# A six-layer graph network on one core: how far ScalarE runs ahead of its output in SAGE3, and VectorE's order in SAGE1 and SAGE2

**Profile.** How to read it: one execution, slowest core, us unless ns; L and a number is a source line. 1 busy time by engine, 2 the same in 40 slices (tenths; PEclk the granted TensorE clock), 3 DMA queues, 4 the chain that set the end, 5 groups by cost and what they waited for, 6 DMA issues and landing times.

```text
span 4741.2 us, 130343 instructions
## 1 busy us (share of the span) xinstructions
PE 3878.4 (82%) x25907; PEld 3179.6 (67%) x25907; DVE 3914.1 (83%) x10417; ACT 3352.6 (71%) x9803; POOL 2491.9 (53%) x2380
## 2 busy tenths in 40 slices
PE   0056668999989999988888888599998999888888
PEld 0011117999979999966666666477776777766666
DVE  6999998888878888877877887677886778788888
ACT  0046768899979998967777777577776777666666
POOL 2000005666656666644444444277776777677776
PEclk9995558999999999999999998799999999999999
DMA  2047665666656666657777777678886888799998
GB/s 64 0 155 224 219 225 185 202 201 201 201 164 201 202 202 200 201 174 239 243 238 238 236 236 233 205 243 249 252 248 210 249 248 251 226 296 315 315 312 284
DMA packets 594773, 1041.47 MB, mean 220 GB/s; under 512 B 127956, under 2 KB 129684, under 8 KB 594699
## 3 DMA queue, kind: packets, MB, share of 16 engines
q1 hardware_dynamic: 518283, 883.84, 56.0%
q0 software_dynamic: 76416, 156.83, 14.0%
HBM read 628.11 MB, written 412.67 MB: 220 GB/s over the span
## 4 chain that ended last, share of the span: by engine, by line
DVE 26%; PE 21%; issue 20%; ACT 11%; DVEq 8%; DMA 7%; POOL 3%; ACTq 2%; SPq 1%; POOLq 0%
PE bank L1551 8%; DVE ring L1301 5%; DVEq L1275 4%; DVE bn L1173 4%; DMA slot_rows<-h_b,idx_four 4%; ACT part L677 3%; PE bank L1558 3%; POOL slot_rows L627 3%; DMA slot_rows<-h_a,idx_four 3%; PE bank L1567 3%; DVE onehot L1261 3%; ACT result L701 2%; DVE xt_sb L1037 2%; ACT ring L738 2%; PE bank L1583 2%
## 5 line engine op out<-in xcount | busy, mean ns | idle before, releaser
L627 POOL DMA_INDIRECT slot_rows<-h_a,idx_four x1176 | 1221.9, 1039 | 1612.4 <-issue 1124.6
L627 POOL DMA_INDIRECT slot_rows<-h_b,idx_four x1176 | 1244.6, 1058 | 589.1 <-issue 511.7
L1301 DVE TENSOR_TENSOR ring<-ring,bank 128x368 f32 x2352 | 1250.5, 532 | 294.6 <-ACT ring L738 90.8
L677 ACT ACTIVATE part<-bank,inv_deg 128x128 f32<-128x128 f32 x2352 | 675.0, 376 | 312.1 <-PE bank L1558 288.1
L1261 DVE TENSOR_SCALAR onehot<-cst,slot_place 128x368 fp32r<-128x368 f32 x2352 | 887.6, 419 | 6.9 <-issue 3.7
L1583 PE MATMUL bank<-cst,x_rows 128*128 128x128 f32 x4704 | 719.5, 277 | 85.7 <-DMA x_rows<-h_b 60.1
L1565 PE MATMUL bank<-onehot,slot_hi 128*128 128x368 f32 x1960 | 738.3, 377 | 19.3 <-issue 9.7
L738 ACT COPY ring<-bank 128x512 f32<-128x512 f32 x1176 | 719.2, 612 | 40.0 <-PE bank L1583 40.0
L1551 PEld LDWEIGHTS bank<-w_l,ring 128*128 128x128 f32 x4704 | 622.4, 196 | 127.3 <-issue 91.9
L1551 PE MATMUL bank<-w_l,ring 128*128 128x128 f32 x4704 | 644.2, 281 | 51.2 <-DVE ring L1313 30.3
L1551 PE MATMUL bank<-w_g,ring 128*128 128x128 f32 x4704 | 686.0, 289 | 0.0
(11 more groups left out here) (172 smaller groups left out, 4627.4 us busy)
## 6 DMA issues: line engine op xcount, KB each, us to landing
h_a<-result SPq DMA_DIRECT2D x588, 256.0 KB
x_rows<-h_a SPq DMA_DIRECT2D x588, 256.0 KB
h_b<-result SPq DMA_DIRECT2D x588, 256.0 KB
x_rows<-h_b SPq DMA_DIRECT2D x588, 256.0 KB
res_rows<-x SPq DMA_DIRECT2D x198, 256.0 KB
res_rows<-residual SPq DMA_DIRECT2D x196, 256.0 KB
out<-result SPq DMA_DIRECT2D x195, 256.0 KB
keys<-x SPq DMA_DIRECT2D x192, 256.0 KB, 3.9
```

The source lines that it names most:

```text
L627: pool.indirect_dma_start(slot_rows[k][:, j, :], None, H_IN[ph][:, :], bass.IndirectOffsetOnAxis(ap=idx_four[r // UN][:, k * PAIR + j:k * ...
L677: last_op = act.activation(part[k][:, at], prod[k % 2][:, at], ACT.Copy, scale=factor[:, bass.ds(b * RPP + i, 1)])
L1301: return dve.tensor_tensor(at, at, slot_banks(ph, k)[j][:, 0:WIN].rearrange("d (i p) -> d i p", i=RPP), ALU.add)
```

**Starting point.**

| | before |
|---|---|
| time, median | 4744.53 us |
| profiled execution: time, span | 4742.96 us, 4741.2 us |
| mean granted TensorE clock | 0.926 of full speed |
| SAGE2, 1600 to 1800 us: PE, DVE, ACT busy | 196.19, 169.12, 180.81 us; 61 ring copies |
| SAGE3, 2400 to 2600 us: PE, DVE, ACT busy | 162.86, 160.26, 148.77 us; 40 ring copies |
| SAGE3, 2400 to 2600 us: granted clock | 0.91 |
| VectorE's cuts of the biases | start at 105.29 us, last one at 117.52 us for 0.22 us |

**Computes.**

```python
def sage(x, src, dst, Wl, bl, Wr):            # three times; relu after the first two
    ssum = segment_sum(x[src], dst)
    mean = ssum / clip(deg(dst), 1.0)[:, None]
    return mean @ Wl + bl + x @ Wr

def graph_conv(x, W, b, src, dst, act):       # three times; relu where act
    m = (x @ W)[src] * rsqrt(deg_out)[src][:, None]
    return relu_if(act, segment_sum(m, dst) * rsqrt(deg_in)[:, None] + b)

h = relu(layernorm(x));  x = x + sage3(sage2(sage1(h)))
h = relu(layernorm(x));  x = x + gcn3(gcn2(gcn1(h)))
```

**Patch.** In SAGE3 ScalarE's stages `rows_out_t`, `stage_idx` and `l_prod_out` stand two blocks further ahead of `l_finish`, and SyncE's loads and `keep` move by two with them; SyncE's `other` (the load of the residual rows, 8 ahead) and ScalarE's `l_deviation` (4 ahead) keep their distance. In SAGE1 and SAGE2 VectorE's step begins with the first ring add, the split of the rows stands between the two adds, and one-hots and `l_combine` come after them. Two smaller moves: SyncE places the biases at the store of block 191 instead of after the last store, and VectorE cuts the biases before `make_keys` instead of after it.

```diff
--- before.py
+++ after.py
@@ -517,9 +517,11 @@
 
                 def store(t, k, r, b, u):
                     store_rows(ph, t, k, r, b)
+                    if ph in SAGES and isinstance(b, int) and b == BLOCKS - 5:
+                        place_bias(ph)
 
                 if ph == SAGE3:
-                    stages = [(18, load), (4, keep), (8, other), (0, store)]
+                    stages = [(20, load), (6, keep), (8, other), (0, store)]
                 elif ph == GCN3:
                     stages = [(11, load), (4, bias), (3, other), (0, store)]
                 elif ph in GCNS:
@@ -527,8 +529,6 @@
                 else:
                     stages = [(11, load), (0, store)]
                 for_ring(sp, stages)
-                if ph in SAGES:
-                    place_bias(ph)
 
             def general_layer(ph):
                 layer_stored(ph)
@@ -755,7 +755,7 @@
                     finish(ph, t, k, r, b)
 
                 if ph == SAGE3:
-                    stages = [(4, l_deviation), (14, rows_out_t), (15, stage_idx), (7, l_prod_out), (0, l_finish)]
+                    stages = [(4, l_deviation), (16, rows_out_t), (17, stage_idx), (9, l_prod_out), (0, l_finish)]
                 elif ph in SAGES:
                     stages = [(8, rows_out_t), (9, stage_idx), (6, round_slots), (1, l_prod_out), (0, l_finish)]
                 elif ph != GCN3:
@@ -1353,12 +1353,12 @@
                 else:
                     stages = [(4, load_starts), (3, fold_margin), (5, split_slots)]
                     if ph in SAGES:
-                        stages.insert(0, (6, onehots))
-                    if ph in SAGES:
-                        stages.append((0, l_combine))
-                    if ph == GCN3:
-                        stages.append((0, l_last_sum))
-                    stages += [(4, add_first), (4, add_second)] if ph in SAGES else [(4, add_first), (6, onehots), (4, add_second)]
+                        stages = [(4, load_starts), (3, fold_margin), (4, add_first), (5, split_slots), (4, add_second), (6, onehots),
+                                  (0, l_combine)]
+                    else:
+                        if ph == GCN3:
+                            stages.append((0, l_last_sum))
+                        stages += [(4, add_first), (6, onehots), (4, add_second)]
                 if ph not in SPLIT:
                     stages = [a for a in stages if a[1] is not split_slots]
                 for_ring(dve, stages)
@@ -1415,8 +1415,8 @@
             begin()
             find_rows()
             check_edges()
+            cut_bias()
             make_keys()
-            cut_bias()
             steps_before = count[0]
 
             def fast():
```

**Forecast.** The prediction took TensorE as the bound in SAGE1 and SAGE2 (196 of 200 us busy). It summed 4744.5 - 62 (small gains) + 108 (SAGE3) to about 4790 us, range 4680 to 4840; slower 0.60.

**Effect.** New time over old: 1.0335, so slower.

The changed kernel takes 4909.39 us (4 runs, 4903.59 to 4911.6) against 4748.68 us before (4 runs): ratio 1.0335, 95% interval 1.0315 to 1.0355, so 3.35% slower. The profiled execution of it spans 4906.9 us against 4741.2 us.

The account below looks back on a forecast made before the run.

Parts of the forecast that it names:

- The term of the sum that was mis-sized: SAGE3, the longer lead: loads of residual rows wait for later outputs, +3.5 to +5.5 us a turn, 24 turns, about +108 us.
- one circle: SAGE3, from VectorE's second add through product, scaling, output and load: three blocks take at least about 13.3 us, before 11.
- VectorE's stop at the loop's end: SAGE3: VectorE stands 6.01 us with ScalarE's copies long made; a longer lead removes nothing there, the stop hides part.
- The late standard deviation: SAGE3: a group's standard deviation comes some 1.5 us late for VectorE, mostly inside its wait for the residual rows.
- The strongest way to the other side: SAGE3 stays as it is because stop and slow blocks refill the lead; small gains give 4685 us; faster had chance 0.30.
- The small gains: Prelude, SAGE1, SAGE2 and layer ends: bias cuts, adds first on VectorE and earlier placing of biases, together -62 us.
- The bias cuts in the prelude: Prelude: the cuts, 12.3 us, fit into VectorE's wait of 18.18 us, -12 us.
- the new order of VectorE: SAGE1 and SAGE2: adds first bring the fold about 1 us earlier, most of 0.65 us in 48 turns, about -25 us.
- the placing of the biases: Ends of SAGE3 and two other layers: earlier placing takes SyncE's issues (8.18 us in SAGE3) out, about -25 us.

**Why the prediction was wrong.**

The prediction had the direction (slower, 0.60) and the place, but 4790 us with 4680 to 4840 us was too low for 4909 us. Point by point:

- **The main cause of the outcome** is that in the third layer, SAGE3, the output of a block stands too late in ScalarE's order. SAGE3 has eight row buffers, and the load of the rows of block n+8 waits for the output of block n. With the lead two blocks longer (loads, ring copies and scaling that much further ahead) that output stands behind the scaling of block n+9, and VectorE waits 9.9 us in eight blocks for rows that are on their way; one turn of the loop (eight blocks) takes 48.6 us where it took 39.2. With the lead alone SAGE3 took 1214.0 us against 1005.4 before, and with the lead shortened by a single block 995.6 us. Giving the rows buffers of their own, loaded twelve blocks ahead, took SAGE3 from 1212 to 1112 us, and also moving the standard deviation two blocks forward took it to 1020 us.
- **The term of the sum that was mis-sized** is that for SAGE3: +108 us forecast (3.5 to 5.5 us in each of 24 turns), +207 us measured (8.6 us). I reckoned one circle: VectorE's second ring add, TensorE's sums and product, scaling, output, load, and VectorE's addition of the rows, 13.3 us for three blocks; and I let VectorE's stop at the loop's end hide part of it. Cut at the additions, the means of all turns between 2080 and 2960 us (21 before, 17 after) show where both steps failed:

  | part of a turn | before | after | difference |
  |---|---|---|---|
  | from the ring add behind the stop to the addition ahead of the fold, four blocks | 14.1 us | 18.4 us | +4.3 |
  | across the fold, to the addition two blocks later | 8.9 us | 13.3 us | +4.4 |
  | from there to the end of the next stop, two blocks | 16.7 us | 16.7 us | 0.0 |

  Across the fold the circle spans two blocks and not three. Once in eight blocks the product waits not for the ring add but for the fold of the ring, and the fold stands behind the addition of the rows in VectorE's order. Behind the stop the circle starts anew, because TensorE's next sums wait for that ring add (5.15 us in the turn shown): it starts at 2430.37 us, the product ends at 2436.50 us, ScalarE then scales and writes two blocks one after the other, and the second output starts its load only at 2443.38 us, which takes 5.74 us. The stop hides only what is lost in the last two blocks ahead of it: it became 1.7 us shorter, 6.9 to 5.2 us, about as much as the 1.62 us that VectorE waits for rows in those two blocks of the turn shown.
- **The clock, left out of the sum**, makes the circle across the fold longer. Between 2100 and 2900 us TensorE waited 76.0 us for the late fold in 17 times, up to 5.2 us, where it had waited 23.0 us in 20, and the product behind it ran at the lower of its two levels. Timeline of TensorE after the change, at one of these folds, the wait here being 3.14 us, and one block later:

```profile
2403.01 2.07 PE L1551 MATMUL bank<-w_l,ring 128*128 128x128 f32 x8 [3.14 <-DVE ring L1313]
...
2405.30 1.92 PE L1558 MATMUL bank<-w_r,xt_sb 128*128 128x128 f32 x8
...
2409.08 1.05 PE L1551 MATMUL bank<-w_l,ring 128*128 128x128 f32 x8
```

  Before, the wait at 2309.18 us was 1.11 us and the first eight matmuls behind it took 1.15 us, not 2.07, and so at every fold between 2080 and 2960 us. So the first and the third part of the product cost about 1.9 us more, inside the circle. Over 24.5 turns this would be some 47 us, an estimate from these rows; no run isolates it. Without it the circle would still take about 11.4 us where the two blocks had taken 8.9, so by this estimate the deadline would have been missed without the clock too. The granted clock of 2400 to 2600 us fell from 0.91 to 0.87. The Trainium skill, TensorE: Matmul & The Clock Gate, Part 1, says that an idle TensorE falls back from 2.4 GHz to 1.2 GHz; the trace agrees, with 2.07 against 1.05 us for the same eight matmuls.
- **The late standard deviation** for each group of four blocks was forecast to come some 1.5 us late, mostly inside the wait for the rows. The changed kernel's trace bears this out: VectorE waited for it three times, 5.8 us in all, in the whole of SAGE3. With the rows in buffers of their own it came into the open, 2.16 us twice a turn. It is a second deadline that the first one hides, and not a part that adds to it: with the standard deviation alone taken two blocks earlier the kernel took 4966.99 us, slower still.
- **VectorE's stop at the loop's end** was rightly left out of what the lead could gain. With no lead, with one block and with two it stayed, 4.8 us and more (8.9 us the longest) once a turn. The row that ended it often names (11 of 23 times before the change) ScalarE's ring copy, but with a lead of one block none of the 20 stops between 2100 and 2900 us names it, and they last as long (135.8 us in all, 6.8 us each), so the copy is not what they wait for; the chain that ended last puts 6.19 us of one such stop down to VectorE's own queue at line 1275, where the ring positions go into registers. The Trainium skill, Runtime: NRT & Kernel Launch, section Instruction fetch mechanics, says that a taken branch to code outside a small window forces a DMA fetch of it before execution goes on. That would fit a long stop only in SAGE3, where VectorE's list has the most stages (15, against 7 in SAGE1); no run here tested it, and whether the fetch or the register loads take the time stays open.
- **The strongest way to the other side**, that the stop at the loop's end would refill the lead, happened in part: in the turn shown no wait for rows stands in the two blocks behind the stop, and the stop itself became shorter, as said. That was far too little to refill the lead.
- **The small gains**: -62 us forecast, about -50 us measured with the lead put back (4691.59 us against 4741.25). The bias cuts in the prelude gave 11.5 us (12 forecast). In SAGE1 and SAGE2, whose span fell by 34.5 us together, TensorE's wait at their ends fell by 4.5 and 3.9 us, so by subtraction some 26 us came from the new order of VectorE (25 forecast). TensorE's busy time between 1600 and 1800 us in SAGE2 bears this out, 199.92 us after 196.19; the product behind the fold, which had stood 0.49 us, now follows without a wait noted. The mis-sized part is the placing of the biases, 25 us forecast: TensorE's waits fell by 8 us at two layer ends, and at SAGE3's end by 4.4 us with the lead put back and 0.5 us with it. SyncE takes as long for its issues as before (8.27 and 7.57 us at SAGE3's end), and now the last stores queue behind them, for which the next layer waits:

```profile
3205.47 8.27 SPq L488 DMA_DIRECT2D b_gcn<-b_cuts  x12
3213.78 7.57 SPq L492 DMA_DIRECT2D roots_of<-wb  x9
3221.40 3.12 SPq L477 DMA_DIRECT2D h_b<-result  x4
3227.47 6.88 SPq L510 DMA_DIRECT2D x_rows<-h_b  x8
```

  This is SyncE's queue after the change: placing, then the last four stores, then the first loads of GCN1.

**What to carry to other kernels.**

When one stage of a software pipeline is moved further ahead, the last stage of the same engine falls back by as much; list everything that waits for that last stage, buffers that it frees above all, and count the blocks from its end to the next use, less the landing of a load. Such a deadline costs nothing until it is missed: here one more block was free and the second cost 217 us, so try such numbers one at a time. Look also for the places in a turn where the circle starts anew or spans fewer blocks (here behind the stop and across the fold), and for a second deadline that the first hides; lifting the hidden one alone made the kernel slower still.

**What the hardware showed that was not expected.**

- A wait in one engine was lengthened by the clock of another. TensorE's product behind a wait of 3.14 us for the fold began with eight matmuls in 2.07 us, behind a wait of 1.11 us with eight in 1.15 us; at all 17 folds between 2080 and 2960 us it was 2.07 us after the change, at all 22 before it 1.15 us.
- Two loads of the same 256 KB within one turn took 5.74 and 3.57 us in the chain; the median from issue to landing between 2100 and 2900 us was 4.4 us. A deadline with less reserve than this spread is missed in some blocks.
- VectorE's stop at the loop's turn costs about 6.8 us in SAGE3 before the change, where VectorE's idle time at the same point of a turn in SAGE2 (1500 to 1900 us), put down to nothing the profile shows, was at most 0.8 us.
